# Transformer block: rotated keys and queries kept in PSUM, and another order of the last pair's work

**Trace summary.** How to read it: one execution, slowest core, us unless ns; L and a number is a source line. 1 busy time by engine, 2 the same in 40 slices (tenths; PEclk the granted TensorE clock), 3 DMA queues, 4 the chain that set the end, 5 groups by cost and what they waited for, 6 DMA issues and landing times.

```text
span 544.7 us, 7598 instructions; the slowest of 8 cores (537.2 to 544.7 us)
## 1 busy us (share of the span) xinstructions
PE 499.6 (92%) x2792; PEld 300.3 (55%) x2792; DVE 367.9 (68%) x601; ACT 230.3 (42%) x452; POOL 315.9 (58%) x157
## 2 busy tenths in 40 slices
PE   5889899999799979997998999799979999599997
PEld 4646555555445535553544455445535457188997
DVE  3788695667756756765667567856757774698742
ACT  1355436435345434353344345345425431153560
POOL 2269177967865785786669656965776980300000
PEclk8999999999899989997999799989979999799999
DMA  8400300010201020020002010101010500000001
GB/s 241 132 0 1 97 2 0 2 40 2 51 0 40 1 49 27 14 50 0 39 2 51 0 40 2 39 1 41 2 39 2 231 1 1 1 2 0 20 20 40
DMA packets 11588, 18.03 MB, mean 33 GB/s; under 512 B 4896, under 2 KB 8480, under 8 KB 11040
## 3 DMA queue, kind: packets, MB, share of 16 engines
q1 hardware_dynamic: 10608, 15.90, 9.5%
q10 hardware_dynamic: 944, 1.64, 1.0%
HBM read 12.13 MB, written 1.10 MB: 24 GB/s over the span
## 4 chain that ended last, share of the span: by engine, by line
PE 65%; DVE 16%; DMA 11%; issue 3%; ACT 2%; ACTq 1%; SPq 1%; POOL 1%; DVEq 0%
PE O L655 16%; PE T L620 10%; PE M L414 9%; PE M L458 5%; PE M L483 5%; DVE mxp L1053 5%; DMA rb<-inverse_sums 5%; PE T L508 4%; PE M L508 4%; PE T L625 4%; DVE q_low L1046 3%; DVE VS L1066 3%; DMA mrows<-top 2%; PE T L473 2%; PE T L441 2%
## 5 line engine op out<-in xcount | busy, mean ns | idle before, releaser
L927 POOL TENSOR_TENSOR acc<-acc,Pt 128x1024 f32<-128x1024 f32 x96 | 232.6, 2423 | 102.3 <-ACT Pt L806 93.4
L1053 DVE TENSOR_REDUCE mxp<-M 128x1 f32<-128x512 f32 x256 | 160.6, 681 | 105.3 <-PE M L458 105.0
L806 ACT ACTIVATE Pt<-T 128x512 f32<-128x512 f32 x256 | 136.7, 599 | 186.9 <-PE T L625 185.6
L655 PE MATMUL O<-Pt,Vp 128*64 128x512 f32 x512 | 133.5, 645 | 0.0
L458 PE MATMUL M<-k_high,q_high 64*128 64x512 f32 x256 | 69.7, 457 | 20.4 <-DVE mxp L1053 20.3
L458 PEld LDWEIGHTS M<-k_high,q_high 64*128 64x128 f32 x256 | 32.3, 187 | 78.1 <-DVE mxp L1053 41.5
L655 PEld LDWEIGHTS O<-Pt,Vp 128*64 128x64 f32 x512 | 34.2, 144 | 66.2 <-issue 51.4
L620 PE MATMUL T<-q_high,k_high 64*128 64x512 f32 x256 | 58.8, 415 | 0.0
L625 PE MATMUL T<-mrows,spread 64*128 64x512 f32 x256 | 56.7, 403 | 2.1 <-DMA mrows<-top 1.8
L620 PE MATMUL T<-q_high,k_low 64*128 64x512 f32 x256 | 55.9, 397 | 0.0
L620 PE MATMUL T<-q_low,k_high 64*128 64x512 f32 x256 | 55.9, 397 | 0.0
(11 more groups left out here) (169 smaller groups left out, 734.1 us busy)
## 6 DMA issues: line engine op xcount, KB each, us to landing
Vp<-VS SPq DMA_DIRECT2D x8, 512.0 KB, 3.0
rb<-inverse_sums SPq DMA_DIRECT2D x12, 256.0 KB, 4.2
w_sb<-in_w SPq DMA_DIRECT2D x2, 1024.0 KB, 9.2
xt<-in_x SPq DMA_DIRECT2D x2, 512.0 KB, 5.9
VS<-in_w_mod ACTq DMA_DIRECT2D x1, 1024.0 KB, 13.8
wp<-in_w_pair SPq DMA_DIRECT2D x8, 128.0 KB, 4.0
cos_sin<-in_rope SPq DMA_DIRECT2D x1, 1024.0 KB, 14.0
wo<-in_w_out SPq DMA_DIRECT2D x1, 1024.0 KB, 6.1
```

The costliest lines, as they stand in the source:

```text
L655: mm = pe.matmul(OB[DH * h:DH * h + DH, :], Vp[u][:, k, DH * h:DH * h + DH], Pt[:, (2 * i + h) % P_RING, :], start=(k == 0), stop=(k == NT ...
L806: act.activation(Pt[:, j % P_RING, :], bank[:, :], ACT.Exp, scale=SCALE).then_inc(t_used, 1)
L927: pool.tensor_tensor(sl, Pt[:, before:before + 2, :] if k == 1 else sl, Pt[:, j % P_RING:j % P_RING + 2, :], ALU.add).then_inc(add_done, 1)
L1053: dve.tensor_reduce(mxp[:, part, at, m % 2:m % 2 + 1], filled("max", p, n, h)[:, :], AX.X, ALU.max)\
```

**Starting point.**

- time, median of 3 runs: 551.1 us (547.49 to 551.83)
- the profiled execution: 546.28 us, span 544.7 us
- mean granted clock of the cores: 0.953 to 0.972
- PE busy: 499.6 us (92%)
- DVE busy: 367.9 us (68%)
- ACT busy: 230.3 us (42%)
- POOL busy: 315.9 us (58%)
- PE idle for DVE's maxima (L458 <- mxp L1053): 20.3 us, 12 times
- one rotation step on DVE, 128x512 (L1036, L1038, L1040): 0.68 to 0.69 us
- rb<-inverse_sums, from issue to landing: 4.2 us

**Task.**

```python
h = layernorm(x) * (1 + ca) + sa                  # six rows of modulation from silu(c) @ wmod
n = layernorm(h) * ln_scale + ln_bias
c_q, c_kv = n @ w_down_q.T, n @ w_down_kv.T       # 128 wide each
q, k, v = c_q @ w_up_q.T, c_kv @ w_up_k.T, c_kv @ w_up_v.T
q, k = rope(q), rope(k)                           # e*cos - o*sin, e*sin + o*cos
p = softmax(q @ k.T / 8)
x = x + ga * (concat_heads(p @ v) @ w_out.T + h)
h = layernorm(x) * (1 + cb) + sb
m1, m2 = products of 16 tokens of h               # the "lora" terms of both weights
x = x + gb * (gelu(h @ (W1 + scale*m1).T + b1) @ (W2 + scale*m2).T + b2)
```

**Patch.**

- The step of `rope` adds in place, in the projection's bank. ScalarE copies the high part of one batch of 512 columns from that bank, and VectorE subtracts the low part from that bank, one batch at a time: four of each for a pair instead of two. TensorE refills such a bank only when its low part is done.
- The order in a step is another one: the four rotations stand at slots 2, 6, 10 and 14, the inverse comes right behind the second maxima, and the product with `VS` behind the third of the first maxima.
- In the step of the last pair the sums of the pair before go the same way through DRAM as all others. The last pair's own sums are made as columns (`column`), inverted as 128 x 8 elements, and spread to rows by products with the identity (`inverse`).
- The output projections of quarters 1 to 3 all stand behind the last pair, and `h3_low` of the first quarter and the lora products change places.
- The first residual multiplies in the bank and adds from there. The second norm's scaling moves from VectorE to ScalarE, and the bias row's addition from VectorE to GpSimd.
- `w1` and `w2` are loaded near the start instead of in the last pair.

```diff
-MAX2 = [... enumerate((0, 1, 3, 5, 7, 9), EARLY)]
-MAX1 = [... enumerate((15, 17, 19, 20, 21, 23, 24, 27, 29, 31))]
+MAX2 = [... enumerate((1, 3, 5, 7, 8, 9), EARLY)]
+MAX1 = [... enumerate((13, 15, 17, 21, 23, 25, 27, 28, 29, 31))]
-ROPE = [(slot, "rope", n) for n, slot in enumerate((2, 6, 10, 10))]
+ROPE = [(slot, "rope", n) for n, slot in enumerate((2, 6, 10, 14))]
-STEP = MAX2[:2] + ROPE[:1] + SUM[:1] + MAX2[2:4] + ROPE[1:2] + SUM[1:] + MAX2[4:] + ROPE[2:3] + ROWS2 + ROPE[3:] + \
-       LOW[:1] + MAX1[:1] + LOW[1:] + INVERT + MAX1[1:5] + NORMALISE + MAX1[5:8] + MAX1[8:9] + ROWS1 + MAX1[9:]
+STEP = MAX2[:1] + ROPE[:1] + SUM[:1] + LOW[:1] + MAX2[1:3] + ROPE[1:2] + SUM[1:] + LOW[1:2] + MAX2[3:] + INVERT + \
+       ROPE[2:3] + ROWS2 + LOW[2:3] + MAX1[:1] + ROPE[3:] + LOW[3:] + MAX1[1:3] + NORMALISE + MAX1[3:9] + ROWS1 + MAX1[9:]
...
-       [(10, "rows2", 1), (10, "sum", 0), (14, "sum", 1), (22, "own_sum", 0), (26, "out", 0), (None, "norm", 0),
-        (26, "out", 1), (30, "turn", 0), (None, "spread", 0), (31, "lora", 0), (31, "lora", 1)]
+LAST = OWN_LAST[:2] + SUM[:1] + OWN_LAST[2:5] + SUM[1:] + OWN_LAST[5:] + \
+       [(None, "invert", 0), (10, "rows2", 1), (None, "normalise", 0), (19, "column", 0), (22, "inverse", 0),
+        (23, "out", 0), (None, "norm", 0), (30, "turn", 0), (None, "spread", 0)]
...
-HIGH_AT = (9, 13)
+HIGH_AT = (3, 7, 11, 15)
...
-TAIL = [("sum", 1), ("norm", 1), ("ffn1", 0), ("out", 2), ("norm", 2), ("turn", 1), ("lora", 2), ("lora", 3), ("out", 3),
-        ("turn", 2), ("norm", 3), ("ffn1", 1), ("ffn2", 0), ("ffn1", 2), ("turn", 3), ("ffn2", 1), ("ffn1", 3),
-        ("ffn2", 2), ("ffn2", 3), ("ffn2", 4)]
+TAIL = [("column", 1), ("lora", 0), ("lora", 1), ("h3_low", 0), ("out", 1), ("norm", 1), ("inverse", 1), ("ffn1", 0),
+        ("turn", 1), ("lora", 2), ("lora", 3), ("out", 2), ("norm", 2), ("ffn1", 1), ("turn", 2), ("ffn2", 0), ("out", 3),
+        ("norm", 3), ("ffn1", 2), ("turn", 3), ("ffn2", 1), ("ffn1", 3), ("ffn2", 2), ("ffn2", 3), ("ffn2", 4)]
...
+            sp.wait_ge(base_done, 2)
+            sp.dma_start(w1_sb[:, :, :], w1).then_inc(w12_in, 16)
+            sp.dma_start(w2_sb[:, :, :], w2).then_inc(w12_in, 16)
...
                 if at >= M_RING:
                     pe.wait_ge(m_used, at - M_RING + 1)
+                    before = M_UNITS[at - M_RING]
+                    if before[0] == "proj" and before[1]:
+                        pe.wait_ge(lo_done, 4 * (before[1] - 1) + before[2] + 1)
...
+            def column_sums(half):
+                bank = m_bank("column", NP - 1, half)
+                pe.wait_ge(add_done, ADDS * (NP - 1) + (half + 1) * ADDS // 2)
+                for h in range(2):
+                    for a in range(TPH):
+                        mm = pe.matmul(bank[:, TPH * h + a:TPH * h + a + 1],
+                                       acc[:, (NP - 1) % 2, h, half * HALF + a * P:half * HALF + (a + 1) * P],
+                                       ones[:, 0:1], start=True, stop=True)
+                mm.then_inc(m_ready, 1)
+            def inverse_rows(half):
+                bank = m_bank("inverse", NP - 1, half)
+                pe.wait_ge(m_used, M_AT["column", NP - 1, half] + 1)
+                for a in range(TPH):
+                    for h in range(2):
+                        mm = pe.matmul(bank[DH * h:DH * h + DH, a * P:(a + 1) * P],
+                                       columns[:, half, TPH * h + a:TPH * h + a + 1].broadcast_to([P, DH]),
+                                       ident[:, :], start=True, stop=True)
+                mm.then_inc(m_ready, 1)
...
-            def high(p, kind):
-                act.wait_ge(m_used, M_AT["proj", p, 2 * kind + 1] + 1)
-                act.activation((k_high, q_high)[kind][p % 2][:, :], rot[:, kind, :], ACT.Copy).then_inc(hi_done, 1)
+            def high(p, n):
+                kind, cols = n // 2, slice(n % 2 * HALF, (n % 2 + 1) * HALF)
+                act.wait_ge(m_used, M_AT["proj", p, n] + 1)
+                act.activation((k_high, q_high)[kind][p % 2][:, cols], MB[M_AT["proj", p, n] % M_RING][:, :], ACT.Copy)\
+                    .then_inc(hi_done, 1)
...
                 dve.wait_ge(turned, 4 * (p - 1) + n + 1)
-                dve.tensor_tensor(rot[:, kind, cols], bank[:, :], swapped[:, kind, cols], ALU.add).then_inc(m_used, 1)
-            def low(p, kind):
-                dve.wait_ge(hi_done, 2 * (p - 1) + 1 + kind)
+                dve.tensor_tensor(bank[:, :], bank[:, :], swapped[:, kind, cols], ALU.add).then_inc(m_used, 1)
+            def low(p, n):
+                kind, cols = n // 2, slice(n % 2 * HALF, (n % 2 + 1) * HALF)
+                dve.wait_ge(hi_done, 4 * (p - 1) + n + 1)
                 high, dst = ((k_high, k_low), (q_high, q_low))[kind]
-                dve.tensor_tensor(dst[p % 2][:, :], rot[:, kind, :], high[p % 2][:, :].bitcast(f32), ALU.subtract)\
+                bank = MB[M_AT["proj", p, n] % M_RING]
+                dve.tensor_tensor(dst[p % 2][:, cols], bank[:, :], high[p % 2][:, cols].bitcast(f32), ALU.subtract)\
                     .then_inc(lo_done, 1)
...
+            def invert_columns(half):
+                bank = filled("column", NP - 1, half)
+                dve.reciprocal(columns[:, half, :], bank[:, 0:NT]).then_inc(m_used, 1)
+            def normalise_own(half):
+                bank, cols = filled("inverse", NP - 1, half), slice(half * HALF, (half + 1) * HALF)
+                dve.wait_ge(o_used, 2 * (NP - 1) + 1 + half)
+                dve.tensor_tensor(VS[:, NP - 1, cols], VS[:, NP - 1, cols], bank[:, :], ALU.mult)\
+                    .then_inc(m_used, 1)
```

More of the change, by code:

```diff
@@ L44 @@
 PV = 2 * NT
+NORMED = NP - 1
 V_UNITS = [(t, f) for f in range(2) for t in range(NT)]
@@ L50 @@
 V_ROWS = V_EARLY + MAXIMA // 2 * V_RATE // 100
-MAX2 = [(slot, "max2", n) for n, slot in enumerate((0, 1, 3, 5, 7, 9), EARLY)]
-MAX1 = [(slot, "max1", n) for n, slot in enumerate((15, 17, 19, 20, 21, 23, 24, 27, 29, 31))]
+MAX2 = [(slot, "max2", n) for n, slot in enumerate((1, 3, 5, 7, 8, 9), EARLY)]
+MAX1 = [(slot, "max1", n) for n, slot in enumerate((13, 15, 17, 21, 23, 25, 27, 28, 29, 31))]
 SUM = [(2, "sum", 0), (6, "sum", 1)]
-ROPE = [(slot, "rope", n) for n, slot in enumerate((2, 6, 10, 10))]
+ROPE = [(slot, "rope", n) for n, slot in enumerate((2, 6, 10, 14))]
@@ L58 @@
 LOW, INVERT, NORMALISE = ([(None, what, n) for n in range(count)]
-                          for what, count in (("low", 2), ("invert", 1), ("normalise", 1)))
+                          for what, count in (("low", 4), ("invert", 1), ("normalise", 1)))
 ROWS1, ROWS2 = [(30, "rows1", 0)], [(10, "rows2", 1)]
-STEP = MAX2[:2] + ROPE[:1] + SUM[:1] + MAX2[2:4] + ROPE[1:2] + SUM[1:] + MAX2[4:] + ROPE[2:3] + ROWS2 + ROPE[3:] + \
-       LOW[:1] + MAX1[:1] + LOW[1:] + INVERT + MAX1[1:5] + NORMALISE + MAX1[5:8] + MAX1[8:9] + ROWS1 + MAX1[9:]
+STEP = MAX2[:1] + ROPE[:1] + SUM[:1] + LOW[:1] + MAX2[1:3] + ROPE[1:2] + SUM[1:] + LOW[1:2] + MAX2[3:] + INVERT + \
+       ROPE[2:3] + ROWS2 + LOW[2:3] + MAX1[:1] + ROPE[3:] + LOW[3:] + MAX1[1:3] + NORMALISE + MAX1[3:9] + ROWS1 + MAX1[9:]
@@ L64 @@
 OWN = [(slot, "max2", n) for n, slot in enumerate((0, 1, 3, 4, 5, 7, 8, 9), MAXIMA // 2)]
-FIRST = OWN[:2] + [(2, "rope", 0)] + OWN[2:5] + [(6, "rope", 1)] + OWN[5:] + [(10, "rope", 2)] + [(10, "rows2", 1)] + \
-        [(10, "rope", 3)] + [(slot, "v", n) for n, slot in enumerate((14, 14), V_LATE)]
-LAST = [(slot, "max2", n) for n, slot in enumerate((0, 1, 3, 4, 5, 7), EARLY)] + \
-       [(10, "rows2", 1), (10, "sum", 0), (14, "sum", 1), (22, "own_sum", 0), (26, "out", 0), (None, "norm", 0),
-        (26, "out", 1), (30, "turn", 0), (None, "spread", 0), (31, "lora", 0), (31, "lora", 1)]
+FIRST = OWN[:2] + ROPE[:1] + LOW[:1] + OWN[2:5] + ROPE[1:2] + LOW[1:2] + OWN[5:] + ROPE[2:3] + ROWS2 + LOW[2:3] + \
+        MAX1[:1] + ROPE[3:] + LOW[3:] + MAX1[1:3] + [(18, "v", V_LATE)] + MAX1[3:4] + [(22, "v", V_LATE + 1)] + \
+        MAX1[4:9] + ROWS1 + MAX1[9:]
@@ L74 @@
+OWN_LAST = [(slot, "max2", n) for n, slot in enumerate((0, 1, 3, 4, 5, 7), EARLY)]
+LAST = OWN_LAST[:2] + SUM[:1] + OWN_LAST[2:5] + SUM[1:] + OWN_LAST[5:] + \
+       [(None, "invert", 0), (10, "rows2", 1), (None, "normalise", 0), (19, "column", 0), (22, "inverse", 0),
+        (23, "out", 0), (None, "norm", 0), (30, "turn", 0), (None, "spread", 0)]
 BEFORE_MOD, BEFORE_H, BEFORE_C = 14, 24, 4
@@ L78 @@
 FIRST_V = 6
-HIGH_AT = (9, 13)
+HIGH_AT = (3, 7, 11, 15)
+NORM_AT = 27
 NEAR_AT = 26
-ROOT_AT = (14,)
+ROOT_AT = (12,)
 SPLIT_AT = 8
@@ L91, in step_items @@
     if p == 0:
-        return FIRST + [item for item in STEP if item[1] in ("low", "max1", "rows1")]
+        return FIRST
     return LAST if p == NP - 1 else STEP
@@ L101, in taken_by_act @@
 def taken_by_act(what, p):
-    return what in ("turn", "v", "rows1", "rows2") or what == "sum" and p < NP - 1
+    return what in ("turn", "v", "rows1", "rows2") or what == "sum"
 def m_unit(p, what, n):
```

(107 more changed lines are left out.)

**Effect.** Faster: a run takes 2.6% less time than it did.

| | before | after |
|---|---|---|
| time, median | 549.9 us (4 runs, 547.49 to 551.83) | 535.4 us (4 runs, 534.16 to 537.03) |
| ratio | | 0.974, 95% interval 0.9687 to 0.9793 |
| span of the slowest core, profiled execution | 544.7 us | 535.2 us |

What follows compares the result with a forecast made beforehand. The prediction took TensorE to set the pace where the change acts, losing time once in each of pairs 1 to 6. Its sum was 551 - 34 (pairs) - 8 (D_sb) + 4 (added products) + 2 (loads) = 515 us, range 503 to 535.

Steps and rivals of the forecast that it cites:

- The stall in the pairs: Pairs 1 to 6: about 3.5 us idle and some 2.2 us of half clock go from each, 34 us in all.
- A steady low part of 0.69 us: VectorE's low parts in the pairs: four steps of about 0.69 us from PSUM instead of 1.22 and 2.73 us.
- The end: Last pair: 8 us gained at the wait for D_sb, about 4 us net lost to column sums and inverse rows.
- the wait on D_sb: Last pair: h3's low part (2.56 us) moves behind D_sb, awaited 5.78 us by TensorE; 8 us gained with lost clock.
- added products: Last pair: column sums and inverse rows, 32 small matmuls, add about 4 us net of the sums they replace.
- Loading w1 and w2 near the first row: Near the start: loading these weights near the first row transfer may cost 2 us.
- The rival, a bank held too long: Projection banks held longer stop TensorE about 2 us in each of 28 batches: about 569 us; slower by over 1%: 0.04.

**Why the prediction was wrong: the loop gave what was forecast, the end took a third of it back.**

**Main cause of the outcome.** The gain comes from pairs 1 to 6: 309.6 us before, 278.2 us after. Most of it comes from the place of one instruction of 0.24 us, VectorE's inverse of a pair's sums. With the inverse alone moved ahead of the last two rotations, and all else as before, the kernel took 523.4 us against 549.2 us, and TensorE's waits for maxima fell from 20.3 to 5.0 us. The loss stands in the rest of the change, the rearranged end above all: with the loop's part of the change alone the kernel took 517.5 us, against 535.4 us with everything.

**The stall in the pairs, forecast at 34 us: right in mechanism and nearly in size.** The prediction said that VectorE's order made TensorE wait about 3 us in each of six pairs, and that the clock then stood at half. In the changed kernel the wait is gone, the granted clock is 1.00 through the pairs, and the stretch is 31.4 us shorter. What the prediction didn't separate is the part of each edit. The round trip of the inverted sums through DRAM began behind the low part of the queries (what is left of the rotated rows after rounding), made for the whole pair in one step; begun earlier, it was hidden. The two long steps that stayed, 2.73 us of low part and 2.31 us of the product of output rows (VS) with the spread inverse, with eight maxima between them, then cost TensorE only 0.66 us. The inverse alone makes the six pairs 24.6 us shorter. With the rest of the loop's change added, low parts of 0.69 us from PSUM among it, and nothing else, they are another 8.6 us shorter (285.0 to 276.4); its edits were not tried one by one.

**A steady low part of 0.69 us: right.** All 28 in the changed kernel take 0.69 us; from SBUF the q_low took 2.51 us on average and the k_low 1.22 us for twice the columns. The Trainium skill (SBUF — State Buffer, "SBUF: two separate sides") says that a VectorE operation with two SBUF inputs and a GpSimd operation take turns at a shared pair of ports, and that the loser waits for the whole instruction. The trace agrees. In the kernel before, pair 3's q_low, with two SBUF inputs, started at 236.13 us and took 2.73 us; GpSimd's additions beside it ended at 237.78 us, 1.08 us before it did:

```profile
232.87 4.91 POOL L927 TENSOR_TENSOR acc<-acc,Pt 128x1024 f32<-128x1024 f32 x2 [2.54 <-ACT Pt L806]
```

In the changed kernel the low part of pair 3 at 236.45 us, with one input in PSUM, took its 0.69 us while GpSimd was adding (232.56 to 237.48 us), and the product of VS with the spread inverse, with two SBUF inputs, still varies (2.05 to 3.27 us by the pair).

**The end, forecast at 4 us less (8 for the wait on D_sb, 4 for added products): wrong, and the step that failed.** It is 11.2 us longer (119.4 to 130.6), and that is about 15 of the 20 us between the 515 us forecast and the 535.4 us measured. The wait of 5.8 us for D_sb, VectorE's operand of the first lora product, went, but the prediction took its price as a gain without asking what TensorE would do next. With one quarter's output projection taken from ahead of it, TensorE comes to the column sums while GpSimd is still adding (up to 2.7 us; with that projection put ahead again 0.5 us, but other waits came behind it and the kernel took 533.6 us). Later it comes to a transposition whose bank is held up by activations on ScalarE, behind a norm, behind VectorE's split of w2 into a high and a low part (5.3 us, with the clock at 0.50 behind it). The order of the end's work makes this last wait. With the split moved behind the norm alone, the wait turned up at the first product with w2 (4.2 us) and the kernel took 535.8 us, no less than the changed kernel. With the output projection of the last quarter put between as well, TensorE's same 739 instructions took 120.4 us on a core with a mean clock of 0.97, where no core of the changed kernel took less than 129.7. Two cores of one execution show this; the others stood at 0.81 in much of the end. What the second norm's move to ScalarE costs by itself was not tried. The added products were sized about right: the column sums and inverse rows took 6.9 us, and they replace about 2.2 us of sums, which is some 4.7 us for the 4 us forecast.

**Loading w1 and w2 near the first row, forecast at 2 us: too small.** The time up to the first product with a row of maxima grew by 2.4 us, and pair 0 lost another 1.3 us. With the loads held until that row had landed both came back, though the kernel's time (533.9 us, with most cores at about 0.8 of the clock in parts of the end) can't be told from the changed kernel's.

**The rival, a bank held too long: in one pair only.** The prediction feared that a projection's bank, held until its low part is done, would stop TensorE in each of 28 batches. TensorE waited 1.4 to 1.6 us for a low part once, in pair 0, ahead of the first product with values; pair 0 took 49.9 instead of 48.1 us with the loop's part of the change alone. In pairs 1 to 6 that wait doesn't appear.

**The sum.** By the medians of the cores, 2.4 us (first row) + 3.1 (pair 0) - 31.4 (pairs 1 to 6) + 11.2 (end) is 14.7 us less, and the time fell by 14.5 us. That these agree so closely is in part luck: they leave out the first stretch, which has the same code and came out 2.6 us longer, and in these two executions the median span of the cores fell by 11.5 us (540.0 to 528.5).

**What to carry to other kernels.**

Look for the start of the longest round trip that an in-order engine waits on, and move that start before splitting the work around it: here 0.24 us moved was worth 25 us. A wait that is taken away at the end of a kernel is a gain only if what the waiting engine needs next is ready; where one engine's chain was longer than the work beside it, changing the order of its links moved the wait, and other work put between filled it. Time each part of a change of many parts by itself: here the fastest of all kernels run had the loop's edits and none of the others.

**What the runs showed of the hardware.**

In the changed kernel with the last quarter's output projection put between two products of the feed-forward part, cores 0 to 5 stood at a granted clock of 0.81 in most of the end, neither 1.00 nor 0.50, while cores 6 and 7 had 1.00 from 460 to 500 us. The end that took 120.4 us on core 7, with TensorE busy for 112.17 us, took 129.0 us on core 1, with TensorE busy for 121.63 us:

```profile
397.00:526.00 129.00, 121.63 (x739) 99.36 (x737) 57.98 (x111) 48.64 (x99) 35.89 (x19) 0.86 0.06 19
```

The Trainium skill (TensorE: Matmul & The Clock Gate, "Seeing it yourself") names a limiter that grants 13/16 of the clock, a state beside the two levels, to a whole die. The trace agrees on the figure (0.81) and not on the die: cores 4 and 5 had it, and 6 and 7 of the same die did not. What set it off in this run was not tried.
